# Scores, maxima, down and output projection in 32-column tiles, three-pass products undivided, a new order of the opening, rows of ones by transfer

## The diff under test

Scores, maxima, `wo` and `down` are issued as four matmuls on 32 columns of weights each, instead of one on 128. The steps of `q`, `kv` and `up`, which were two pieces of three matmuls, become one piece of six. The planner counts 100 ns for each change between full-width and 32-column steps, and no longer adds 180 ns to each values unit. The opening has a new order: chunk 0's projections are drained before chunk 1 is normalised, and the first round's maxima stand ahead of chunk 1's `q`. The rows of ones in `k_stack` are written by two transfers instead of a VectorE memset, and the first keys are stacked by transfers of SyncE's queue instead of ScalarE's.

```diff
-PIECES = {"q": DH, "kv": DH, "wo": 2, "up": DH, "down": MT}
+PIECES = {"wo": 2, "down": MT}
+CHANGE = 100
+PE_STEPS = ("scores", "values", "max", "maxrows", "fill")
...
+def is_full(step):
+    return step[0] == "fill" and step[1] not in ("wo", "down")
...
+    def starts(self, step):
+        change = CHANGE if step[0] in PE_STEPS and self.full != is_full(step) else 0
+        return max(self.ready(step), self.pe) + change
...
     def take(self, step):
+        if kind in PE_STEPS and self.full != is_full(step):
+            self.pe += CHANGE
+            self.full = not self.full
...
-            done = self.on_pe(180 + 1.695 * columns(c, j), ready)
+            done = self.on_pe(1.695 * columns(c, j), ready)
...
-        _, _, q = min((max(model.ready(q[-1][1]), model.pe), q[-1][0], n) for n, q in enumerate(queues)
+        _, _, q = min((model.starts(q[-1][1]), q[-1][0], n) for n, q in enumerate(queues)
...
-    intro += fill("xT", 0, DH) + [("ones",)] + stats("ln1", 1) + stats("xn1", 1)
-    intro += fill("kv", 0, 1) + fill("q", 0, 1) + [("middle", "kv", 0, 0), ("middle", "q", 0, 0)]
-    intro += fill("q", 0, DH)[DH:] + fill("v", 0, 1) + [("middle", "q", 0, 1), ("split", "up")]
+    intro += fill("xT", 0, DH) + fill("kv", 0, 1) + fill("q", 0, 1) + stats("ln1", 1)
+    intro += [("middle", "kv", 0, 0), ("middle", "q", 0, 0)] + fill("q", 0, DH)[1:] + fill("v", 0, 1)
+    intro += [("middle", "q", 0, 1)] + stats("xn1", 1) + fill("xT", 1, DH)
+    intro += fill("mod", 0, 2)[1:] + fill("gate", 0, B) + [("gates",), ("split", "up")]
-    begin = fill("mod", 0, 2)[1:] + fill("gate", 0, B) + fill("xT", 1, DH) + [("gates",)]
-    begin += fill("kv", 1, 1) + fill("q", 1, 1)
-    begin += maxima(0, 0) + [("negmax", 0, 0), ("maxrows", 0, 0), ("middle", "kv", 1, 0)]
-    begin += [("middle", "q", 1, 0)] + fill("q", 1, DH)[DH:] + fill("v", 1, 1) + [("middle", "q", 1, 1)]
+    begin = fill("kv", 1, 1) + maxima(0, 0) + [("negmax", 0, 0), ("maxrows", 0, 0)] + fill("q", 1, 1)
+    begin += [("middle", "kv", 1, 0), ("middle", "q", 1, 0)] + fill("q", 1, DH)[1:] + fill("v", 1, 1)
+    begin += [("middle", "q", 1, 1)]
...
+                elif kind == "ones":
+                    sp.wait_ge(s_row, 1)
+                    for r in range(ROWS, SHIFT_ROWS):
+                        sp.dma_start(k_stack[r:r + 1, :, :].rearrange("a g (t n) -> a (g t) n", n=P), ones[:])\
+                            .then_inc(s_ones, DMA)
...
-                elif kind == "ones":
-                    nc.vector.memset(k_stack[ROWS:SHIFT_ROWS, :, :].bitcast(F32), pair_of_ones).then_inc(s_ones, 1)
...
+            def narrow(to, w, moving, start=True, stop=True):
+                for t in range(P // VW):
+                    last = nc.tensor.matmul(to[slices(t, VW)], w[:, slices(t, VW)], moving, start=start, stop=stop,
+                                            skip_group_check=True)
+                return last
...
-                    nc.tensor.matmul(psum[:, bank_of[step], first:], k_stack[0:SHIFT_ROWS, g, slices(key_tile(c, j))],
-                                     q_stack[0:SHIFT_ROWS, c % 2, GH * g + h, first:],
-                                     start=True, stop=True).then_inc(s_scores, 1)
+                    narrow(psum[:, bank_of[step], first:], k_stack[0:SHIFT_ROWS, g, slices(key_tile(c, j))],
+                           q_stack[0:SHIFT_ROWS, c % 2, GH * g + h, first:]).then_inc(s_scores, 1)
...
-                    nc.tensor.matmul(psum[:, bank_of[step], 0:wide],
-                                     q_stack[0:ROWS, c % 2, GH * g + m, slices(i)],
-                                     k_stack[0:ROWS, g, keys:keys + wide],
-                                     start=True, stop=True).then_inc(s_max_ready, 1)
+                    narrow(psum[:, bank_of[step], 0:wide], q_stack[0:ROWS, c % 2, GH * g + m, slices(i)],
+                           k_stack[0:ROWS, g, keys:keys + wide]).then_inc(s_max_ready, 1)
...
-                        last = nc.tensor.matmul(to[:, slices(i, D)], relu[:, k, slices(2 * n + i)],
-                                                wdown_g[:, k, :], start=(k == 0), stop=(k == MT - 1))
+                        last = narrow(to[:, slices(i, D)], relu[:, k, slices(2 * n + i)], wdown_g[:, k, :],
+                                      k == 0, k == MT - 1)
```

More of the change, by code:

```diff
@@ L124, in te_time @@
     if step[0] == "fill":
-        return (3 if step[1] in SPLIT else 4) * CHUNK if step[1] in PIECES else 2 * CHUNK
+        return 6 * CHUNK if step[1] in SPLIT else 4 * CHUNK if step[1] in PIECES else 2 * CHUNK
     return 0
+def is_full(step):
+    return step[0] == "fill" and step[1] not in ("wo", "down")
 def max_width(step):
@@ L142, in __init__ @@
         self.exps, self.frees = [], []
+        self.full = True
         self.drained = [0.0] * FILLS_ALONE
@@ L197, in ready @@
         elif what == "kv":
-            when.append(self.get("h", "xT", c, piece))
+            when.append(self.get("h", "xT", c, DH - 1))
         elif what == "v":
@@ L207, in ready @@
         elif what == "up" and n == 0:
-            when.append(self.get("h", "hT", c, piece))
+            when.append(self.get("h", "hT", c, DH - 1))
         elif what == "down" and n == 0 and piece < MT // 2:
@@ L283, in take @@
             if what in SPLIT:
-                cost = 690
+                cost = 1380
             else:
@@ L352, in project @@
         steps = fill("kv", c, 1) + fill("q", c, 1) + [("middle", "kv", c, 0)]
-        return steps + fill("q", c, DH)[DH:] + [("middle", "q", c, 0)] + fill("v", c, 1) + [("middle", "q", c, 1)]
+        return steps + fill("q", c, DH)[1:] + [("middle", "q", c, 0)] + fill("v", c, 1) + [("middle", "q", c, 1)]
     def stats(kind, c):
@@ L439, in make_plan @@
     intro = [("load", 0), ("load_raw", "qkv"), ("load_mod",), ("load", 1), ("load_raw", "up"), ("load", 2),
-             ("load", 3), ("load_back", 0)]
+             ("load", 3), ("ones",), ("load_back", 0)]
     intro += stats("ln1", 0) + [("split", "qkv")] + stats("xn1", 0) + fill("mod", 0, 1)
-    intro += fill("xT", 0, DH) + [("ones",)] + stats("ln1", 1) + stats("xn1", 1)
-    intro += fill("kv", 0, 1) + fill("q", 0, 1) + [("middle", "kv", 0, 0), ("middle", "q", 0, 0)]
-    intro += fill("q", 0, DH)[DH:] + fill("v", 0, 1) + [("middle", "q", 0, 1), ("split", "up")]
-    begin = fill("mod", 0, 2)[1:] + fill("gate", 0, B) + fill("xT", 1, DH) + [("gates",)]
-    begin += fill("kv", 1, 1) + fill("q", 1, 1)
-    begin += maxima(0, 0) + [("negmax", 0, 0), ("maxrows", 0, 0), ("middle", "kv", 1, 0)]
-    begin += [("middle", "q", 1, 0)] + fill("q", 1, DH)[DH:] + fill("v", 1, 1) + [("middle", "q", 1, 1)]
+    intro += fill("xT", 0, DH) + fill("kv", 0, 1) + fill("q", 0, 1) + stats("ln1", 1)
[5 more added lines that the diff above has]
+    begin += [("middle", "q", 1, 1)]
     kept = fill("down", last - 1, CT // 2)[MT:]
@@ L566, in adaln_block @@
         causal = sb("causal", [P, CHUNK])
+        ones = sb("ones", [GROUPS * SLOTS * CT, P], BF16)
         mhalf = sb("mhalf", [P, CT])
@@ L628, in adaln_block @@
         s_const = sem("constants_ready")
+        s_row = sem("row_of_ones_ready")
         s_ones = sem("shift_rows_of_keys_ready")
@@ L734, in _ @@
                         .then_inc(s_wmod[1], DMA)
-                elif (splits(step) or kind == "middle") and step[1:3] != ("kv", 0):
+                elif splits(step) or kind == "middle":
                     what, c = step[1:3]
@@ L773, in _ @@
             nc.gpsimd.memset(mone[:], -1.0).then_inc(s_const, 1)
+            nc.gpsimd.memset(ones[:], 1.0).then_inc(s_row, 1)
             pool.wait_ge(s_cleared, 3)
@@ L865, in split_high @@
                 nc.scalar.activation(part[0][:, n, :], psum[:, bank, :], ACT.Copy).then_inc(s_hi, 1)
[L867 to L872, removed]
             for step in plan:
@@ L908, in _ @@
                     nc.scalar.activation(part[1][:, n, :], rest[:, n, :], ACT.Copy).then_inc(s_mid, 1)
[L909 to L912, removed]
                 if not ends(step):
@@ L933, in _ @@
                     split_high(step, DH)
-                    if c == 0:
-                        stack_first_keys(0, s_hi)
                 elif what == "ctxT":
@@ L948, in _ @@
         def _(dve):
-            pair_of_ones = float(np.array([0x3F803F80], np.uint32).view(np.float32)[0])
             for step in plan:
@@ L1087, in _ @@
                         if (c, g) == (0, 0):
-                            pe.wait_ge(s_ones, 1)
+                            pe.wait_ge(s_ones, 2 * DMA)
                     if h == 0 and unit_no[(c, g, j)] >= PROBS:
                         assert place[("values", *units[unit_no[(c, g, j)] - PROBS])] < place[step]
-                    nc.tensor.matmul(psum[:, bank_of[step], first:], k_stack[0:SHIFT_ROWS, g, slices(key_tile(c, j))],
-                                     q_stack[0:SHIFT_ROWS, c % 2, GH * g + h, first:],
```

(29 more changed lines are left out.)

## The computation

```python
mod = (_silu(c) @ w_mod).reshape(2, 6, 1, -1)
sa, ca, ga, sb, cb, gb = (mod[:, n] for n in range(6))
ga = (2 * (ga >= 0) - 1) * jnp.maximum(jnp.abs(ga), 0.25)        # gb likewise
h = _layernorm(x) * (1 + ca) + sa
q = (h @ wq.T).reshape(b, s, 4, 4, 16)                            # k, v: (b, s, 4, 16)
att = jnp.einsum('bsgmd,btgd->bgmst', q, k) / 4.0                 # causal, then softmax
x = x + ga * (jnp.einsum('bgmst,btgd->bsgmd', att, v).reshape(b, s, 256) @ wo.T)
h = _layernorm(x) * (1 + cb) + sb
x = x + gb * (jax.nn.relu(h @ W1 + b1) @ W2 + b2)
```

## Baseline

| | before |
|---|---|
| median of 3 runs | 1206.65 us |
| the profiled execution, its own time | 1207.16 us |
| its span in the trace | 1205.4 us |
| PE (TensorE matmul) busy | 1148.4 us, 95% |
| DVE (VectorE) busy | 854.2 us, 71% |
| ACT (ScalarE) busy | 769.5 us, 64% |
| PE's share of the chain that ended last | 80% |
| PE busy, 80 to 150 us / 150 to 1150 us | 66.1 of 70 us / 986.4 of 1000 us |
| PE busy, first 80 us | 50.4 us |
| mean granted TensorE clock | 0.979 |

### Profiler output for the unedited kernel

How to read it: one execution, slowest core, us unless ns; L and a number is a source line. 1 busy time by engine, 2 the same in 40 slices (tenths; PEclk the granted TensorE clock), 3 DMA queues, 4 the chain that set the end, 5 groups by cost and what they waited for, 6 DMA issues and landing times.

```text
span 1205.4 us, 19120 instructions
## 1 busy us (share of the span) xinstructions
PE 1148.4 (95%) x6720; PEld 529.7 (44%) x6720; DVE 854.2 (71%) x2252; ACT 769.5 (64%) x1583; POOL 196.5 (16%) x350
## 2 busy tenths in 40 slices
PE   4689999999999999999999999999999999999988
PEld 4433444533445443334454544454344443333357
DVE  4679877878778888872467667787877888876020
ACT  3455775477764768767665477547776466877841
POOL 2333221112110111101132142111211001110020
PEclk9788999999999999999989999999999999999999
DMA  6900040002200002100114104000210000000000
GB/s 220 122 10 2 3 65 1 20 17 47 22 1 9 28 1 46 22 1 1 36 24 45 52 33 66 2 18 1 50 17 2 9 11 1 2 1 1 1 18 18
DMA packets 32113, 31.52 MB, mean 26 GB/s; under 512 B 4369, under 2 KB 31249, under 8 KB 32017
## 3 DMA queue, kind: packets, MB, share of 16 engines
q1 hardware_dynamic: 30992, 29.38, 12.7%
q10 hardware_dynamic: 1024, 0.92, 0.3%
HBM read 10.10 MB, written 4.19 MB: 12 GB/s over the span
## 4 chain that ended last, share of the span: by engine, by line
PE 80%; ACT 8%; DVE 2%; issue 1%; DMA 1%; SPq 0%; POOL 0%; DVEq 0%; POOLq 0%; ACTq 0%
PE psum L1108 21%; PE psum L1123 18%; PE psum L1092 17%; PE psum L1204 9%; ACT probs L883 4%; PE psum L1074 3%; PE psum L1075 3%; PE psum L1076 3%; PE psum L1189 2%; ACT xn L891 1%; PE psum L1176 1%; PE psum L1159 1%; ACT hT L924 1%; PE psum L1180 1%; ACT o_sb L898 1%
## 5 line engine op out<-in xcount | busy, mean ns | idle before, releaser
L883 ACT ACTIVATE probs<-psum 128x512 f32<-128x512 f32 (+3 forms) x1280 | 610.0, 539 | 339.4 <-PE psum L1092 336.4
L959 DVE TENSOR_REDUCE row_max<-psum 128x1 f32<-128x512 f32 x768 | 506.5, 685 | 84.4 <-PE psum L1123 80.6
L1123 PE MATMUL psum<-k_stack,q_stack 96*128 96x512 bf16 (+3 forms) x1280 | 398.7, 354 | 6.4 <-DMA q_stack<-part 2.2
L1092 PE MATMUL psum<-q_stack,k_stack 98*128 98x512 bf16 (+3 forms) x1280 | 383.9, 352 | 8.5 <-issue 4.5
L964 DVE CUSTOM_DVE_ANT_0 scratch<-psum,causal 128x128 bf16<-128x128 f32 (+3 forms) x512 | 243.4, 485 | 89.5 <-issue 61.8
L1108 PE MATMUL psum<-probs,values 128*32 128x512 f32 (+3 forms) x2560 | 302.7, 545 | 3.0 <-POOL probs L846 1.4
L846 POOL TENSOR_SCALAR_AFFINE_SELECT probs<-probs 128x256 f32<-128x256 f32 x256 | 105.8, 416 | 792.2 <-ACT probs L883 791.1
L1123 PEld LDWEIGHTS psum<-k_stack,q_stack 96*128 96x128 bf16 x1280 | 111.9, 98 | 255.1 <-ACT probs L883 80.9
L1092 PEld LDWEIGHTS psum<-q_stack,k_stack 98*128 98x128 bf16 x1280 | 120.3, 98 | 179.5 <-ACT probs L883 48.0
L1204 PE MATMUL psum<-wdown_g,relu 128*128 128x256 f32 x512 | 130.3, 383 | 0.0
L1204 PEld LDWEIGHTS psum<-wdown_g,relu 128*128 128x128 f32 x512 | 94.7, 191 | 19.9 <-issue 1.5
(11 more groups left out here) (89 smaller groups left out, 635.9 us busy)
## 6 DMA issues: line engine op xcount, KB each, us to landing
q_stack<-part SPq DMA_DIRECT2D x96, 128.0 KB, 4.6
xs<-x SPq DMA_DIRECT2D x8, 512.0 KB, 4.1
out<-xs SPq DMA_DIRECT2D x16, 256.0 KB, 2.1
k_stack<-part SPq DMA_DIRECT2D x42, 64.0 KB, 2.8
wdown_g<-w_down SPq DMA_DIRECT2D x2, 1024.0 KB, 8.9
relu<-w_mod SPq DMA_DIRECT2D x1, 1024.0 KB, 7.7
probs<-w_up SPq DMA_DIRECT2D x1, 1024.0 KB, 10.3
relu<-w_mod ACTq DMA_DIRECT2D x1, 512.0 KB, 5.5
```

The costliest lines, as they stand in the source:

```text
L883: nc.scalar.activation(probs[:, u % PROBS, h, first:], psum[:, bank_of[step], first:], ACT.Exp, scale=SCALE).then_inc(s_exp, 1)
L959: nc.vector.tensor_reduce(to, psum[:, bank, :], AX_X, ALU.max).then_inc(s_max_free, 1)
L1092: nc.tensor.matmul(psum[:, bank_of[step], first:], k_stack[0:SHIFT_ROWS, g, slices(key_tile(c, j))], q_stack[0:SHIFT_ROWS, c % 2, GH * g + ...
L1123: nc.tensor.matmul(psum[:, bank_of[step], 0:wide], q_stack[0:ROWS, c % 2, GH * g + m, slices(i)], k_stack[0:ROWS, g, keys:keys + wide], st ...
```

## Measured

Faster: a run takes 4.0% less time than it did.

The changed kernel takes 1159.37 us (median of 4 runs, 1158.53 to 1160.07) against 1206.54 us for the kernel before (4 runs, 1205.73 to 1208.43): a ratio of 0.9604, 95% interval 0.9589 to 0.9618, 47.2 us less. The profiled execution took 1159.13 us, with a span of 1157.4 us.

The account below looks back on a forecast made before the run. The prediction took TensorE to bound the kernel, busy 98.6% from 150 to 1150 us. From 1207 us it took 40 us for tile-shape visits and 8 us for the opening: about 1159 us, between 1125 and 1200.

Parts of the forecast that it names:

- a visit to the other shape: TensorE, at values units: going to the other tile shape costs about 0.22 us; 320 units pay 70 us.
- narrow bf16 products keep the pace: TensorE: four 32-column bf16 products must run abreast in the 0.22 us of one full-width product.
- The rival: Wide scores and maxima: 0.30 us instead of 0.22, some 1800 times, adds 144 us, about 1300 us; chance of slower 0.15.
- the small loss that the prediction allowed for: TensorE, 128-column pieces: only these may lose a little when issued as narrow products; no size given.
- The shape term: TensorE tile-shape visits: 320 units pay 70 us, 30 us stays for full-width steps, leaving a gain of about 40 us.
- The 30 us set aside: Full-width steps left (`up`, `q`, `kv`, transposes): 176 visits alone would pay 39 us; with some grouped, 30 us taken.
- The step that failed is the opening: Opening: new order takes most of ScalarE's 9.81 us idle off the path to the first maxima, counted 8 us.

## Afterwards

### Why the time came out as predicted, and one term did not

The main cause of the 47.2 us is that TensorE changes its tile shape (between weights of 128 and of 32 columns) 172 times instead of 692 while it works through the values units. With all else of the change kept and only the products made 128 columns wide again, the kernel took 1201.46 us; with the narrow products alone put into the kernel before, 1182.13 us, at 430 changes. PE's busy time in that stretch fell by 58.2 us for 520 changes fewer, 0.112 us each. A part of it is not the shape's: PE worked 17.5 us of the stretch at granted clock 0.50 (1.2 GHz) before and 6.8 us after, and if half of such time is lost (an estimate from the pitch of 0.43 us there, against 0.22 us at 1.00), about 53 us are left, 0.10 us a change; between the other kernels it is 0.08 to 0.10 us in the same way. The rows show the price at each place: 0.09 us ahead of a values unit and 0.14 us behind it (1.00 us until the next product, 0.86 us after the change), both gone after the change. The change of data type between these steps is not the cause: a three-pass product in fp32r between wide bf16 scores has no surplus in the kernel before, and one of 0.31 us between narrow ones, with the narrow products alone put in.

- **That TensorE bounds the kernel, and that a visit to the other shape, a change there and one back, costs 0.22 us**, was right: the rows give 0.23 us at a values unit, and 0.16 to 0.20 us for two changes by the busy time above. At three-pass products between narrow ones a visit costs about 0.30 us.
- **That narrow bf16 products keep the pace** was right: four of 512 columns follow four others after 0.22 us, as one wide product did. The rival, narrow products at 0.30 us and 1300 us in all, did not come about. On 128 columns the median pitch of four narrow products is 0.058 us against 0.060 us for one wide one, at full clock and without idle time: the small loss that the prediction allowed for does not show.
- **The shape term** was 70 us for 320 visits, less 30 us for the visits that stay: 40 us. The stretch became 46.0 us shorter, about 5 us of it by the clock (the estimate above), so that some 41 us are the shape's. That this is so near 40 us is partly luck, since two errors in it cancel. The 30 us set aside were too much: with three-pass products of six matmuls and a planner that groups them there are about 86 visits, not most of 176, and they cost some 17 to 22 us. And idle time was put at nothing: PE idles 12.2 us longer in the stretch (32.3 against 20.1 us), and 58.2 less 12.2 is the 46.0 that were measured. When the planner does not count the change, there are 282 changes, 2.6 us less idle time, and 1163.94 us: 110 changes more cost only 4.6 us.
- **The step that failed is the opening**: the prediction counted 8 us, since "the new order takes most of that off the path to the first maxima". The idle time of 9.81 us on ScalarE was there, but more than half of it came from another cause. The statistics it waited for stood on VectorE behind the memset of the rows of ones, 4.33 us; in the changed kernel with the old order ScalarE idled 9.80 us with the memset and 4.24 us with the ones by transfer. The times were 1159.64 and 1152.56 us: the transfers are worth 7.1 us. The rest of the idle time did go with the new order, but it was lost again by the first maxima, which stand still for 6.46 us: the new order costs 6.8 us (1159.37 against 1152.56 us; by the spread of the runs either figure is good to about 2 us). Together they bring next to nothing (1159.37 against 1159.64 us), and with the first keys' transfers the first scores start 1.5 us earlier than before, not 8.
- **What the new order costs** is settled in part. It puts the gates on VectorE and the split of the `up` weights on GpSimd side by side, right ahead of the first maxima; one gates step of 0.69 us then takes 4.87 us. With the split moved behind chunk 1's projections the kernel took 1156.35 us, 3.0 us less (about 2 us if each is set against the kernel before of its own runs), and the first scores came 4.0 us earlier (58.34 against 62.33 us), though another step of VectorE then waited about 2 us for the same subtraction. The rest, some 4 us, was not isolated. The traces offer one candidate: in the new order the products for modulation and gates run from 28.18 to 37.25 us, behind chunk 1's transposes, at a granted clock of 0.71 from 30 to 40 us; in the old order they run from 22.61 to 28.11 us, and the clock is 1.00 from 20 to 30 us.

So it is luck that the total of 1159 us was met so closely: the stretch of the values units brought 6 us more than the 40 us counted for it, most of that by the clock as far as the estimate goes, and the opening 6.5 us less than its 8.

The Trainium skill bears on the main cause: the page "TensorEngine Tiling (Array Packing)", under "Key Properties", says that a change of the tiling mode drains the engine. The trace agrees that a change costs time, and gives the price that the page does not: 0.08 to 0.10 us for each change over the whole stretch, 0.09 and 0.14 us at a values unit. That the cause within the engine is a drain, no run here shows.

### What to carry to other kernels

Where one stage of a TensorE-bound kernel works in small tiles, look at the pitch just ahead of and behind it: if the engine pays for each change of shape, put the neighbours into the same tiles even when their products fill the whole array, and group what must stay wide. An idle engine in front of a step names the step it waits for, not the reason why that one is late; follow the wait one engine further back before you price a new order. Test each part of a change that has several parts alone: here one part of the opening took back what another had brought.

### What the hardware showed

That VectorE and GpSimd hold each other up was not expected, nor how much: a VectorE step of 0.69 us lasted 4.87 us and ended 0.5 us after GpSimd's subtraction did, and a cast of 0.17 us (the kernel before and the old order both show 0.17 us) lasted 2.12 us and ended 0.03 us after it. Neither row shows it as idle time, it stands in the length of the instruction. Not every step is held: a reduction of 16 columns that ran just ahead of that cast, beside the same subtraction, kept its 0.18 us. The reverse is seen too: the same subtraction took 5.28 us where it met a VectorE product of two tensors in SBUF, and 4.50 us elsewhere. The Trainium skill, "SBUF — State Buffer", under "SBUF: two separate sides", calls the port pair that the two engines share an exclusive lock held for a whole instruction; these rows agree.

A memset of two partitions by 5120 float32 columns took 4.33 us on VectorE, more than three times the four statistics steps behind it (1.40 us on 128 partitions).
